# Last attention's output norm: the exponential's table loaded behind the square root, the residual one unit later

## The chip, the cores and the metric

The kernel runs on one NeuronCore of one Trainium2 chip. The metric is the device time of one launch in microseconds (us), the median of three runs. Engines are named as the profile names them: PE is the matrix engine (PEld its weight loads), DVE the vector engine, ACT the scalar engine (activation functions from a loaded table), POOL the general-purpose engine, SP the engine that issues most DMAs. Each works through its own instruction list in order; semaphores tie the lists together.

## The reference, cut to what matters

A stack of four attention and four feed-forward layers on x (2 x 1024 rows of 256). The change lies in the last attention. There the 1024 normalised rows of a batch are the queries, and the 77 context rows together with those 1024 rows are keys and values: 16 heads of width 64, 1101 keys.

```python
sim = jnp.einsum('bhid,bhjd->bhij', q, k)
attn = jax.nn.softmax(sim, axis=-1)
out = jnp.einsum('bhij,bhjd->bhid', attn, v)
out = out.transpose(0, 2, 1, 3).reshape(b, m, INNER)
out = jnp.einsum('bne,ed->bnd', out, Wout)
return layer_norm(out, g_o, b_o)      # rsqrt(var + 1e-5), then gain and bias
...
x = x + jnp.tanh(g_xattn[3]) * _L3_xattn_ref(...)
```

The output of the attention is projected, normalised over its 256 columns (the output norm) and added to x (the residual). The layer behind it (stage 7 in the kernel) normalises x again and runs a small network over it.

## The kernel before

Stages 0 to 7 run one after the other; stage 6 is the last attention, stage 7 the last feed-forward layer. Stage 6 is a software pipeline written out by hand: every engine has its own loop over units `u` (0 to 127, and a few more to drain), and the order of the calls in the body of that loop is the order of the engine's work.

A unit is one pair of heads for 128 queries. Unit 8n+j is query tile j of head pair n; head pairs 0 to 7 are the first batch, 8 to 15 the second. Two units make a group g = u // 2 of 256 queries. What happens to unit u:

- PE: `scores(u)`, which waits until both exponentials of unit u-1 are done, because the scores lie in one set of PSUM banks. Then `ctx_turn(u-1)` turns the 77 context columns of the unit before. In even units `sums_turn` spreads the reciprocal sums of the group before, and pieces of the next head pair's projections follow. In odd units `weigh(g)` multiplies the weights of group (u-3)//2 with the values.
- DVE: the maxima of the scores (L2513 to L2521), then, after ACT's exponentials, two 32x32-block transposes (L2529). In odd units the reciprocal of the sums (L2534). At the start of an even unit it copies out what `weigh` made (L2510).
- ACT: copies out `ctx_turn` (L1776) and `sums_turn` (L1780), runs the two exponentials of the unit (L1791, each waiting for DVE's maximum, L1790) and in even units copies out the pieces (L1736 to L1752).
- POOL and DMAs move the transposed blocks to where `weigh` reads them.

Eight groups end a row block: when g % 32 is 28 to 31, the last head pair of a batch is done for 256 queries, and the output can be projected. This happens in the even units u = 2g + 4: units 60, 62, 64, 66 for the first batch, 124, 126, 128, 130 for the second. In such a unit

- PE runs `project(g)` (L1238) at the end of the unit, 16 matmuls into one bank;
- DVE runs `normed(g)` (L2465) at the end of the unit: mean and variance of the projected rows, variance plus epsilon (L2475), and rows less mean times gain into a buffer `s6_z[g % 2]` (L2477);
- ACT waits for that and runs the square root (L1800). Square root and exponential are not in one table, so a table load stands in front of the square root and another in front of the next exponential;
- DVE runs `added(g)` (L2481) at the end of the next, odd unit: reciprocal (L2487), rows times reciprocal added to x (L2489), and statistics of the new x for stage 7 (L2493, L2496).

After the last `added` come the variances for stage 7 (L2555), a square root on ACT (L1807), the normalised rows, the GELUs of stage 7 (L1815) and its second matrix layer, for which PE turns the rows (L1293).

The banks 5 to 7 of PSUM go round: a PE step that writes one of them waits (`free_bank`, L1177) until the step three before it in that rotation has been copied out. So the pieces of an even unit wait for the copy L2510 of that unit, and so does `project` where there are no pieces (from unit 120 on).

Of the kernel before, what the change touches and what calls it, by code (L numbers as in the profile page):

```python
# [13 lines left out]
ACT = mybir.ActivationFunctionType  # L14
# [5 lines left out]
NT = T // P  # L20
# [31 lines left out]
def build(nc, A, out, stages=ALL_STAGES):  # L52

    ctx = ExitStack()
    with ctx:
        def sb(name, shape, dt=F32):
            return ctx.enter_context(nc.sbuf_tensor(name, shape, dt))
# [26 lines left out]
        small = sb("small", [P, 640])  # L84
        zero = sb("zero_row", [P, DX])
# [3 lines left out]
        def cut(region, at, *shape, rows=P, dt=F32):  # L89

            n = int(np.prod(shape))
            words = n if dt == F32 else n // 2
            v = region[0:rows, at:at + words]
            if dt != F32:
                v = v.bitcast(dt)
            if len(shape) == 2:
                v = v.rearrange("p (a b) -> p a b", a=shape[0])
            if len(shape) == 3:
                v = v.rearrange("p (a b c) -> p a b c", a=shape[0], b=shape[1])
            return v  # L100
# [10 lines left out]
        s0_kfs = cut(AR, 8192, NG, B * C)  # L111
        s0_vo = cut(AR, 8192 + 2464, B, NF, D)
        vo_t = cut(WO, 0, 4, 8, D, rows=C)
        ln_bias, sqrt_cell = cut(small, 320, NT), cut(small, 141, 1)
        s4_wk = cut(WE, 0, KD, H * DH)
        s4_wv = cut(WE, 2048, KD, H * DH)
        s4_wqt = cut(WE, 4096, 8, D)
# [263 lines left out]
        for u in range(NU + 5):  # L381
            even = u % 2 == 0
# [21 lines left out]
        def r6_bank(key):  # L404

            return 5 + r6_no[key] % 3

        def copied(eng, key):

            eng.wait_ge(*r6_sb[key])  # L410
# [1008 lines left out]
        def _(act):  # L1419
# [309 lines left out]
            def stage6():  # L1729
                tr = tr_no[6]  # L1730
                act.wait_ge(w_in[6], 16 * 7)
                act.wait_ge(ln_var, ln_no[6] + 2)
                act.activation(lnsd[:, 8:NT], lnve[:, 8:NT], ACT.Sqrt).then_inc(ln_std, 1)
                act.wait_ge(ln_nb, half_no[6] + 1)

                def piece(n, j, bank):  # L1736

                    kind, lo, hi = PIECES[j]
                    if kind == "q":
                        return act.activation(s6_q[n % 2][:, lo:hi], PS[:, bank, :], ACT.Copy, scale=DH ** -0.5)  # L1740
                    if kind == "k":
                        return act.activation(s6_k[n % 2][:, lo:hi], PS[:, bank, 0:hi - lo], ACT.Copy)
                    full = min(hi, 8) - lo
                    last = act.activation(s6_v[n % 2][:, lo:lo + full].rearrange("p a n -> p (a n)"), PS[:, bank, 0:full * P], ACT.Copy)
                    if hi == NKT:
                        last = act.activation(s6_v[n % 2][0:C, 8], PS[0:C, bank, full * P:full * P + P], ACT.Copy)
                    if lo == 0:
                        if n < 2:
                            act.wait_ge(z6_in, 1)
                        act.activation(s6_kx[n % 2][0:64, 0], PS[0:64, bank, 2 * P:2 * P + C], ACT.Copy)  # L1750
                        last = act.activation(s6_kx[n % 2][64:P, 1], PS[64:P, bank, 2 * P:2 * P + C], ACT.Copy)
                    return last  # L1752

                def filled(key):

                    act.wait_ge(r6_mm, r6_no[key] + 1)
                    return r6_bank(key)

                for j in range(0, 8, 2):
                    if j < 4:  # L1760
                        for t in range(8 + 2 * j, 12 + 2 * j):
                            act.activation(XN[:, t, :], X[:, t, :], ACT.Identity, bias=ln_bias[:, t:t + 1], scale=lnrs[:, t:t + 1]).then_inc(ln_xa, 1)
                    act.wait_ge(c6_mm, j + 1)
                    piece(0, j, j).then_inc(c6_sb, 1)
                for u in range(NU + 5):
                    even = u % 2 == 0
                    n, j = u // 8 + 1, u % 8
                    if u - 1 in N7:
                        t = N7[u - 1]
                        bank = filled(("n", t))  # L1770
                        act.activation(XNT[:, :, t * P:(t + 1) * P], PS[:, bank, 0:D].rearrange("p (k n) -> p k n", k=KD), ACT.Copy).then_inc(r6_act, 1)
                    if 1 <= u <= NU:
                        v = u - 1
                        g, c0 = v // 2, (v % 2) * P
                        bank = filled(("c", v))
                        act.activation(s6_ptc[g % 2][:, :, c0:c0 + P], PS[0:C, bank, 0:2 * P].rearrange("p (h n) -> p h n", h=2), ACT.Copy).then_inc(r6_act, 1)  # L1776
                    if even and 2 <= u < NU + 2:
                        g = (u - 2) // 2
                        bank = filled(("r", g))
                        act.activation(s6_r[g % 2], PS[:, bank, 0:2 * P], ACT.Copy).then_inc(r6_act, 1)  # L1780
                    if u < NU:
                        g = u // 2
                        if u == 0:
                            for i in range(2):
                                act.wait_ge(ln_tr, 8 * tr + 5 + i)
                                rows_copy6(2 + i, 5 + i)
                        if u >= 2:
                            moved(act, u - 2)
                        for h in range(2):
                            act.wait_ge(a6_mx, 2 * u + h + 1)  # L1790
                            act.activation(s6_p[u % 2][h], s6_sc[h], ACT.Exp, bias=s6_nm[:, u % 2, h:h + 1],  # L1791
                                           accum_out=s6_sm[:, g % 2, 2 * (u % 2) + h:2 * (u % 2) + h + 1]).then_inc(a6_p, 1)
                    if even and n < 16:
                        for i in (j, j + 1):
                            piece(n, i, filled(("w", n, i))).then_inc(r6_act, 1)
                    if even and u >= 4 and (u // 2 - 2) % 32 >= 28:
                        g = u // 2 - 2
                        t = 8 * (g // 32) + 2 * (g % 4)
                        copied(act, ("o", g))
                        act.activation(lnsd[:, t:t + 2], lnve[:, t:t + 2], ACT.Sqrt).then_inc(o6_sd, 1)  # L1800
                    if u == 73:
                        act.wait_ge(ln_var, ln_no[7] + 1)
                        act.activation(lnsd[:, 0:8], lnve[:, 0:8], ACT.Sqrt).then_inc(ln_std, 1)
# [104 lines left out]
        def _(dve):  # L1908
# [533 lines left out]
            def stage6():  # L2442
# [38 lines left out]
                def added(g):  # L2481

                    t = 8 * (g // 32) + 2 * (g % 4)
                    no = 4 * (g // 32) + g % 32 - 27
                    dve.wait_ge(x6_b, 1)
                    dve.wait_ge(o6_sd, no)
                    link(dve.reciprocal(lnrs[:, t:t + 2], lnsd[:, t:t + 2]))  # L2487
                    for i in range(2):
                        last = dve.scalar_tensor_tensor(out=X[:, t + i, :], in0=s6_z[g % 2][:, i], scalar=lnrs[:, t + i:t + i + 1], in1=X[:, t + i, :],  # L2489
                                                        op0=ALU.mult, op1=ALU.add)  # L2490
                    link(last)
                    for i in range(2):
                        last = dve.bn_stats(lnst[:, t + i, :], X[:, t + i, :])  # L2493
                    link(last)
                    for i in range(2):
                        last = dve.bn_aggr(lnmv[:, t + i, :], lnst[:, t + i, :])  # L2496
                    link(last)
# [4 lines left out]
                for u in range(NU + 6):  # L2502
                    even = u % 2 == 0
                    if even and 4 <= u < NU + 4:
                        g = (u - 4) // 2
# [20 lines left out]
                    if u < NU:  # L2526
                        for h in range(2):
                            dve.wait_ge(a6_p, 2 * u + h + 1)
                            dve.transpose(s6_pm[u % 2][:, h], s6_pm[u % 2][:, h]).then_inc(t6_done, 1)  # L2529
                        if not even:  # L2530
                            g = u // 2
                            if g >= 2:
                                dve.wait_ge(r6_mm, r6_no["r", g - 2] + 1)
                            dve.reciprocal(s6_rc[:, g % 2], s6_sm[:, g % 2]).then_inc(a6_rb, 1)  # L2534
                    if even and u >= 4 and (u // 2 - 2) % 32 >= 28:
                        normed(u // 2 - 2)
                    if not even and u >= 5 and ((u - 1) // 2 - 2) % 32 >= 28:
                        added((u - 1) // 2 - 2)
                    if u == 72:
                        row_vars7(0)  # L2540
# [174 lines left out]
```

## Time and profile before

| | us |
|---|---|
| median of 3 runs (2142.63 to 2143.0) | 2142.96 |
| the profiled execution | 2142.78 |
| its span in the trace | 2140.9 |
| PE busy | 1954.5 (91%) |
| DVE busy | 1485.3 (69%) |
| ACT busy | 975.0 (46%) |
| POOL busy | 752.8 (35%) |
| mean granted clock of PE | 0.957 |

Times inside the span are counted from its start; the profiled execution is 1.88 us longer than its span. A busy share is a mean over stages with different limits; what a change in one stage is worth is read from that stage. In a row of a timeline the first number is the start, the second the length, and the bracket at the end is the idle time of the engine in front of it and what ended that. A granted clock of 1.00 is 2.4 GHz, 0.50 is 1.2 GHz; a mean in between is a stretch with both.

### The profile page before, as it was taken

Reading aid. Unit: us, or ns where it says so; the run is one execution under the profiler, and the core shown is the slowest. Engines: PE = TensorE matmul, PEld = TensorE weight load, DVE = VectorE, ACT = ScalarE, POOL = GpSimd, SP = SyncE. Lnnn points to the kernel's source line nnn. Section 1 sums busy time; section 2 is a strip of 40 time slices with the busy share of each in tenths; the row PEclk is TensorE's granted clock in tenths of the full one; section 3 lists DMA queues with packets and bytes.
Section 4 is the critical chain, followed back from the end, with each engine's and each line's share of the span. In section 5 each row is a group of like instructions: output and inputs, shape, how many; then the busy total and the mean of one; then the engine's idle time right before and its main releaser. Section 6 shows DMA issues by size and latency. Waiting matters only on the chain.

```text
span 2140.9 us, 32958 instructions
## 1 busy us (share of the span) xinstructions
PE 1954.5 (91%) x11541; PEld 1319.1 (62%) x11541; DVE 1485.3 (69%) x2932; ACT 975.0 (46%) x2083; POOL 752.8 (35%) x1146
## 2 busy tenths in 40 slices
PE   6997899688799979988879999999989999998899
PEld 3884899434499967874555555555655555554554
DVE  5774111475244458877868999999779999998655
ACT  5662334343012252227855555555445555554445
POOL 1002111002312200000026777777546777777400
PEclk9897899888999999998989999999999999999999
DMA  3703799304299860002002333333213333333201
GB/s 112 203 2 111 268 327 327 113 0 145 97 298 320 284 218 1 1 8 77 1 20 71 81 81 81 81 81 81 63 42 76 78 80 82 80 77 81 51 1 39
DMA packets 191184, 226.85 MB, mean 106 GB/s; under 512 B 28939, under 2 KB 167085, under 8 KB 191021
## 3 DMA queue, kind: packets, MB, share of 16 engines
q1 hardware_dynamic: 183725, 201.98, 32.2%
q0 software_dynamic: 7296, 22.78, 3.2%
q8 instruction: 93, 1.52, 0.3%
q14 instruction: 70, 0.57, 0.1%
HBM read 127.64 MB, written 29.91 MB: 74 GB/s over the span
## 4 chain that ended last, share of the span: by engine, by line
PE 45%; ACT 5%; DVE 4%; issue 1%; ACTq 0%; DVEq 0%
PE ps L641 41%; ACT w_odd L1791 3%; PE ps L1206 1%; PE ps L1207 1%; PE ps L1107 1%; DVE small L2520 1%; ACT L1791 0%; DVE w_odd L2529 0%; DVE small L2404 0%; ACT arena L1780 0%; PE ps L1116 0%; ACT xn_tok L1643 0%; DVE small L2516 0%; DVE arena L2477 0%; DVE lnst L2470 0%
## 5 line engine op out<-in xcount | busy, mean ns | idle before, releaser
L1902 POOL COPY arena<-w_odd 32x512 f32<-32x512 f32 x1024 | 623.7, 609 | 293.0 <-DVE w_odd L2529 240.7
L641 PE MATMUL ps<-arena,w_odd 128*128 128x128 f32 (+4 forms) x2352 | 441.9, 443 | 3.0 <-DVE arena L2196 1.2
L641 PE MATMUL ps<-arena 128*64 128x256 f32 (+4 forms) x3248 | 392.2, 370 | 8.3 <-DVE arena L2327 4.4
L2529 DVE STREAM_TRANSPOSE w_odd<-w_odd 128x1024 f32<-128x1024 f32 x256 | 315.8, 1244 | 25.4 <-ACT w_odd L1791 17.1
L641 PEld LDWEIGHTS ps<-arena 128*64 128x64 f32 (+4 forms) x3248 | 258.3, 155 | 120.1 <-issue 22.5
L1791 ACT ACTIVATE w_odd<-ps,small 128x1101 f32<-128x1101 f32 x256 | 301.0, 1178 | 53.2 <-DVE small L2521 52.2
L641 PEld LDWEIGHTS ps<-arena,w_odd 128*128 128x128 f32 (+3 forms) x2352 | 246.8, 188 | 107.3 <-issue 102.0
L2520 DVE TENSOR_REDUCE small<-ps 128x1 f32<-128x589 f32 (+1 forms) x256 | 253.6, 991 | 16.4 <-PE ps L641 16.4
L1776 ACT ACTIVATE arena<-ps 77x256 f32<-77x256 f32 x128 | 48.6, 379 | 321.8 <-PE ps L1207 321.7
L1886 POOL DMA_INDIRECT token_rows<-arena x62 | 59.9, 965 | 306.4 <-DVE arena L2217 306.4
L641 PE MATMUL ps<-xn_feat,w_even 128*128 128x512 f32 (+1 forms) x352 | 141.2, 533 | 6.1 <-DVE xn_feat L2101 1.9
L1882 POOL DMA_INDIRECT expert_rows_in<-xn_tok,arena x48 | 46.5, 968 | 266.0 <-DVE arena L2180 252.0
L1893 POOL MEMSET w_even<- 128x308 f32 x1 | 0.4, 355 | 343.5 <-DVEq L346 343.5
L1572 ACT ACTIVATE arena<-ps,arena 128x128 f32<-128x128 f32 x184 | 67.3, 367 | 93.2 <-PE ps L641 82.4
L641 PE MATMUL ps<-arena,w_even 128*128 128x256 f32 (+2 forms) x608 | 107.5, 330 | 0.5 <-DVE x_res L1977 0.5
L641 PE MATMUL ps<-w_even,xn_feat 128*128 128x128 f32 (+1 forms) x576 | 100.9, 321 | 3.3 <-DVE out_feat L2510 2.2
L641 PE MATMUL ps<-xn_feat,w_odd 128*128 128x512 f32 x224 | 103.7, 604 | 0.0
L641 PE MATMUL ps<-w_odd,arena 128*128 128x256 f32 (+1 forms) x436 | 101.5, 379 | 0.0
L641 PEld LDWEIGHTS ps<-arena,w_even 128*128 128x128 f32 x608 | 94.6, 192 | 8.5 <-DVE x_res L1977 0.6
L2217 DVE TENSOR_SCALAR arena<-ps,arena 128x256 f32<-128x256 f32 x62 | 30.0, 484 | 96.9 <-PE ps L641 96.9
L1592 ACT ACTIVATE arena<-ps 128x128 f32<-128x128 f32 (+1 forms) x117 | 32.2, 276 | 142.1 <-PE ps L641 139.0
L2516 DVE TENSOR_REDUCE small<-ps 128x1 f32<-128x512 f32 x128 | 88.0, 688 | 10.9 <-PE ps L641 7.7
(397 smaller groups left out, 3016.5 us busy)
## 6 DMA issues: line engine op xcount, KB each, us to landing
arena<-w_odd SPq DMA_DIRECT2D x1024, 64.0 KB
w_odd<-in_s_w SPq DMA_DIRECT2D x32, 1024.0 KB
w_odd<-in_s_wgu SPq DMA_DIRECT2D x30, 704.0 KB
w_even<-in_s_w SPq DMA_DIRECT2D x15, 1024.0 KB
arena<-expert_rows_in SPq DMA_DIRECT2D x62, 130.0 KB
w_odd<-in_s_wd SPq DMA_DIRECT2D x30, 256.0 KB
out_feat<-in_s_wgu SPq DMA_DIRECT2D x10, 704.0 KB, 4.2
expert_rows_in<-zero_row POOLq DMA_DIRECT2D x1, 5070.0 KB, 32.9
```

The costliest lines, as they stand in the source:

```text
L641: return pe.matmul(o, lhsT, rhs, start=start, stop=stop, **kw)
L1572: act.activation(s1_h[q][:, m], PS[:, (M * i + m) % 4, 0:TS], ACT.Gelu, bias=s1_bt[w][:, m:m + 1]).then_inc(per["mu_act", 1], 1)
L1592: act.activation(s3_s[0:rows, u % 2, 0:TS], PS[0:rows, u % 4, 0:TS], ACT.Silu).then_inc(per["mu_act", 3], 1)
L1776: act.activation(s6_ptc[g % 2][:, :, c0:c0 + P], PS[0:C, bank, 0:2 * P].rearrange("p (h n) -> p h n", h=2), ACT.Copy).then_inc(r6_act, 1)
L1791: act.activation(s6_p[u % 2][h], s6_sc[h], ACT.Exp, bias=s6_nm[:, u % 2, h:h + 1], accum_out=s6_sm[:, g % 2, 2 * (u % 2) + h:2 * (u % 2) + ...
L1882: pool.indirect_dma_start(xs_dram[st], bass.IndirectOffsetOnAxis(ap=pos_i[:, j, t:t + 1], axis=0), XNE[:, t, :], None)\
L1886: pool.indirect_dma_start(yt_dram[st], bass.IndirectOffsetOnAxis(ap=es_t[:, i:i + 1], axis=0), mx_y[st][i % 2][:, 0], None)\
L1902: pool.tensor_copy(s6_d[u % 4][32 * j:32 * j + 32, :, 256 * i:256 * i + 256], s6_pm[u % 2][32 * i:32 * i + 32, :, 256 * j:256 * j + 256]). ...
L2217: dve.tensor_scalar(mx_y[st][v % 2][:, j], PS[:, 4 + n % 2, 0:D], es_xg[:, v, 1:2], None, ALU.mult).then_inc(per["md_sb", st], 1)
L2516: dve.tensor_reduce(s6_cm[:, u % 2, 0:1], psf[:, 0:512], AX.X, ALU.max, negate=True)
L2520: link(dve.tensor_reduce(m, s6_rest[h], AX.X, ALU.max, negate=True))
L2529: dve.transpose(s6_pm[u % 2][:, h], s6_pm[u % 2][:, h]).then_inc(t6_done, 1)
```

## The change

Two things, in stage 6 alone. On ACT, each of the eight square roots of the output norm is followed by one exponential of one column (128 x 1) from a row of zeros into a spare cell; nothing reads the cell. On DVE, `added(g)` of the first three groups of each four is called one unit later, in the even unit, in front of `normed(g + 1)`; that of the fourth group stays in the odd unit.

```diff
-        ln_bias, sqrt_cell = cut(small, 320, NT), cut(small, 141, 1)
+        ln_bias, sqrt_cell, exp_cells = cut(small, 320, NT), cut(small, 141, 1), cut(small, 144, 8)
...
                         copied(act, ("o", g))
+                        no = 4 * (g // 32) + g % 4
                         act.activation(lnsd[:, t:t + 2], lnve[:, t:t + 2], ACT.Sqrt).then_inc(o6_sd, 1)
+                        act.activation(exp_cells[:, no:no + 1], zero[:, 0:1], ACT.Exp)
...
+                    if even and u >= 6 and 28 <= (u // 2 - 3) % 32 < 31:
+                        added(u // 2 - 3)
                     if even and u >= 4 and (u // 2 - 2) % 32 >= 28:
                         normed(u // 2 - 2)
-                    if not even and u >= 5 and ((u - 1) // 2 - 2) % 32 >= 28:
+                    if not even and u >= 5 and ((u - 1) // 2 - 2) % 32 == 31:
                         added((u - 1) // 2 - 2)
```

## Rows read from the trace of the kernel before

**Rows 1.** The page, part 4: the chain that ended last, shares by engine.
```profile
PE 45%; ACT 5%; DVE 4%; issue 1%; ACTq 0%; DVEq 0%
```
**Rows 2.** Windows over both places of the output norm: length, busy times, PEclk, DMA.
```profile
1526.00:1612.00 86.00, 74.15 (x434) 48.20 (x434) 66.34 (x136) 37.77 (x66) 34.66 (x56) 1.00 0.18 45
...
1983.00:2054.80 71.80, 64.27 (x329) 42.97 (x327) 44.98 (x107) 21.97 (x36) 24.61 (x40) 0.93 0.16 37
```
**Rows 3.** PE's waits from 1480 to 1620 us: total, times, longest.
```profile
PE ps L641 <- ACT w_odd L1791: 7.5, 5, 2.0
PE ps L641 <- DVE out_feat L2510: 3.2, 3, 1.1
```
**Rows 4.** Timeline of ACT, units 60 and 61.
```profile
1520.01 1.28 ACT L1800 ACT_TABLE_LOAD   x1
1528.33 0.20 ACT L1800 ACTIVATE lnsd<-lnve 128x2 f32<-128x2 f32 x1 [7.04 <-DVE arena L2477]
1528.82 0.38 ACT L1776 ACTIVATE arena<-ps 77x256 f32<-77x256 f32 x1 [0.29 <-PE ps L1207]
1530.37 1.28 ACT L1791 ACT_TABLE_LOAD   x1 [1.17 <-DVE small L2521]
1531.66 1.18 ACT L1791 ACTIVATE w_odd<-ps,small 128x1101 f32<-128x1101 f32 x1
```
**Rows 5.** Timeline of PE, units 61 and 62: weigh, scores, pieces.
```profile
1528.71 4.11 PE L641 MATMUL ps<-arena 128*64 128x256 f32 x36
...
1534.15 0.53 PE L641 MATMUL ps<-w_even,w_odd 128*128 128x154 f32 x2 [1.32 <-ACT w_odd L1791]
...
1538.65 1.16 PE L641 MATMUL ps<-w_even,xn_feat 128*128 128x128 f32 x8 [1.10 <-DVE out_feat L2510]
```
**Rows 6.** Timeline of DVE, units 61 to 63.
```profile
1530.11 0.16 DVE L2521 TENSOR_TENSOR small<-small 128x1 f32<-128x1 f32 x1
...
1535.35 0.13 DVE L2487 RECIPROCAL lnrs<-lnsd 128x2 f32<-128x2 f32 x1
...
1538.17 0.42 DVE L2510 TENSOR_TENSOR out_feat<-ps,arena 128x256 f32<-128x256 f32 x1
...
1548.06 0.76 DVE L2470 BATCH_NORM_STATS2 lnst<-ps 128x6 f32<-128x256 f32 x2 [3.27 <-PE ps L641]
```
**Rows 7.** Timeline of PE, units 126 to 130.
```profile
2002.01 0.53 PE L641 MATMUL ps<-w_even,w_odd 128*128 128x154 f32 x2 [1.76 <-ACT w_odd L1791]
...
2006.93 1.99 PE L641 MATMUL ps<-w_even,xn_tok 128*128 128x256 f32 x8
...
2013.94 0.42 PE L641 MATMUL ps<-w_even,w_odd 128*128 128x154 f32 x2
...
2023.36 0.72 PE L641 MATMUL ps<-ident,small 128*64 128x128 f32 x8 [0.90 <-DVE small L2534]
2026.61 3.75 PE L641 MATMUL ps<-w_even,xn_tok 128*128 128x256 f32 x8 [2.53 <-DVE out_feat L2510]
...
2035.67 4.11 PE L641 MATMUL ps<-arena 128*64 128x256 f32 x36
2040.81 1.99 PE L641 MATMUL ps<-w_even,xn_tok 128*128 128x256 f32 x8 [1.03 <-DVE out_feat L2510]
```
**Rows 8.** Windows on PE's clock in units 126 and 128.
```profile
2002.00:2007.00 5.00, 4.99 (x21) 2.26 (x21) 4.83 (x14) 0.38 (x1) 3.41 (x6) 0.66 0.22 52
...
2026.50:2030.50 4.00, 3.89 (x9) 3.19 (x10) 0.00 (x0) 0.00 (x0) 2.06 (x4) 0.50 0.33 80
```
**Rows 9.** Timeline of DVE, the norm behind unit 126's projection.
```profile
2014.15 0.76 DVE L2470 BATCH_NORM_STATS2 lnst<-ps 128x6 f32<-128x256 f32 x2 [1.50 <-PE ps L641]
```
**Rows 10.** Timeline of ACT, last square root of stage 6 and start of stage 7.
```profile
2050.09 0.20 ACT L1800 ACTIVATE lnsd<-lnve 128x2 f32<-128x2 f32 x1 [12.04 <-DVE arena L2477]
2052.78 0.21 ACT L1807 ACTIVATE lnsd<-lnve 128x8 f32<-128x8 f32 x1 [2.50 <-DVE lnve L2555]
2053.01 1.28 ACT L1815 ACT_TABLE_LOAD   x1
```

## The prediction

> **What bounds the kernel now.** I read the chain of the page first: PE holds most of it, yet ACT and DVE have a few per cent each [rows 1]. So the question is not which engine is busiest but where PE stands still. Windows over the two places that the change touches answer it: in 86 us around units 60 to 68 PE is busy 74.15, so nearly 12 us are idle at a full clock; in the 71.8 us of units 124 on it is busy 64.27, and there the granted clock is only 0.93 [rows 2]. A gain can come from these idle times and from that clock, from nowhere else. PE's list of waits then names the first place's releasers: ACT's exponential (L1791) ends five waits of 7.5 us in all, DVE's copy L2510 three of 3.2 us [rows 3].
>
> The timelines say why. In unit 61 DVE delivers the maximum at 1530.27 [rows 6], and ACT, free since its copy L1776 ended at 1529.20, only then loads the exponential's table: 1.28 us, then the exponential at 1531.66 [rows 4]. PE's `weigh` ended at 1532.82, but the next scores wait for the second exponential until 1534.15 [rows 5]. Behind that, DVE runs `added` from 1535.35 to 1538.17 (2.82 us) in front of L2510 [rows 6], and PE's pieces wait for L2510, 1.10 us [rows 5]. At the end of the same unit DVE stands idle 3.27 us, waiting for the projection [rows 6]. So one step lies where it holds PE up, and there is idle time for it one unit later.
>
> **The load, part by part.** Removed from the path: the load in front of the first exponential of units 61, 63, 65, 67, 125 and 127; rows 4 show one of the six. Added on ACT behind each square root: a load and a one-column activation, say 0.20 like the 128x2 square root [rows 4]. With them ACT has, from 1528.33: square root 0.20, load 1.28, cell 0.20, copy 0.38, together 2.06, so 1530.4 to 1530.5 with the gaps. The maximum allows the exponential at 1530.37. It starts at about 1530.45 instead of 1531.66: 1.2 us. The bounds are 1.28 (the whole load) and 0.9 (the copy and the gaps at twice that). PE takes it all: second exponential and scores come at 1532.95, still just behind the end of `weigh` at 1532.82 [rows 5]. The copy L1776 comes some 1.5 us later; only steps of the next unit need it, and these start after 1536. Six times 1.2 is 7.2 us.
>
> The table moves also at the end, where no exponential follows. Units 128 and 130 now load the exponential's table for nothing, and the square roots behind them need their own again. The one in unit 130 has ACT idle for 12.04 us in front of it, which hides all of that. A square root's load does not wait for its data: the one at 1520.01 ran 8 us ahead of its activation [rows 4]. Behind the last square root (end 2050.29) come load, cell, load: 2.76 and gaps, 2053.1; L1807 now starts at 2052.78 [rows 10]. That is 0.35 late, and L1807 stands ahead of the GELUs. Bounds: 0 (stage 7 hides it) and 1.3 (this load waits for its data, as the exponential's did in rows 4). I take 0.35, because L1807 follows a single wait as L1800 does.
>
> **The residual, part by part.** `added` leaves its place in front of L2510 for the groups that end in units 60, 62, 64 and 124, 126, 128. In the first batch the three waits of 3.2 us go [rows 3]. In unit 128 there are no pieces; `project` itself waits 2.53 us for L2510, after `sums_turn` ended at 2024.08. The reciprocal that releases `sums_turn` is the last step ahead of `added`, so L2510 (0.42) now runs beside `sums_turn` (0.72), and 2.5 us go [rows 7]. In unit 130 `weigh` ends at 2039.78 and `project` starts at 2040.81; with only L2510 between them it starts at 2040.3: 0.5 us. No DMA moves with `added`, and nothing on ACT, POOL or SP waits for it; the square root it needs is a unit old by then.
>
> What hides it in its new place is the projection. L2510 can start 1.2 us after the unit's scores do (1535.35 against 1534.15); from L2510 to the end of the transposes DVE took 6.62 us (1538.17 to 1548.06 less 3.27) [rows 5, 6]. So `added` would end 1.2 + 6.62 + 2.82 = 10.64 us after the scores start. In unit 62 the projection ends 3.4 us (scores and sums) + 9.41 (pieces and projection) = 12.81 after it: 2.2 us to spare, and units 64 and 66 have more or as long pieces. Unit 126 has none: 3.4 + 7.22 (2006.93 to 2014.15) [rows 7, 9] = 10.62, no cover left. I put 0.1 us there; the bounds are 0 and 2.8, all of `added`.
>
> **The clock.** In unit 126 the scores start after 1.76 us without PE work, and the clock then falls: 0.66 on the mean from 2002 to 2007 [rows 8]; scores to projection take 4.92 us, against 3.4 in unit 62 [rows 5, 7]. In unit 128, after three pauses in 5 us, PE runs at 1.2 GHz (0.50) from 2026.5 to 2030.5 [rows 8]; its projection takes 9.06 us where that of unit 126 took 7.01 [rows 7]. After the change the first pause is near 0.55 us, and of the three only the one of 0.9 in front of `sums_turn` stays. That gives 1.5 and 2.05 us if the clock stays up. Bounds: 0 and 3.55 together; pauses up to 2.0 us at the first place left it at 1.00 [rows 2, 3], so length alone does not decide, but shorter pauses are nearer to those.
>
> **The sum.** 7.2 + 3.2 + 2.5 + 0.5 + 1.5 + 2.05 - 0.1 - 0.35 = 16.5 us. The profiled execution took 2142.78 us, 0.18 below the median. Forecast: 2126.3 us.
>
> The Trainium skill (ScalarE: Activation LUTs, "What ACT_TABLE_LOAD costs") speaks against so many switches: beside the load of about 1283 ns it charges each with about 1380 ns of drain. The trace agrees on the load (1.28) and not on the drain: the load at 2053.01 begins 0.02 us after an activation's end, and the exponential follows its load at once [rows 4, 10]. With that drain the six gains of 1.2 would turn into losses of about 0.2.
>
> **The rivals.**
> 1. The clock stays low in units 126 and 128: the sum is 12.95, the time 2129.8. For it: how much activity PE shows around unit 126 is little changed. Against it: the pauses get shorter by two thirds. 0.16.
> 2. A load directly behind an activation costs twice its row: 2.56 instead of 1.28. Then the exponential starts where it does now, 1531.7; 7.2 are lost, the pause of unit 126 and its 1.5 stay, and the two more loads of the tail cost 2.6: 16.5 - 7.2 - 1.5 - 2.6 = 5.2, time 2137.6. Rows 10 speak against it. 0.04.
> 3. The change does not do what it says: the one-column exponential brings no table that the next unit uses, and a load stays at L1791. Only the residual's part is left, 3.2 + 2.5 + 0.5 + 2.05 - 0.1 - 0.35 = 7.8, time 2135.0. It is the same function as the one in the units, so I see no reason for it. 0.04.
> 4. Slower: `added` in front of `normed` on DVE. Should DVE come to `added` only when the projection is done, the norm, the next maxima and the next exponentials stand back by 2.82 us in five units (62, 64, 66, 126, 128), and pauses that long would lower the clock, some 2 us more each: 24 against 12.95 gained, time 2154. It needs the transposes to end 3 us later than counted here in every even unit; it turns into a loss of 0.2% at 4.1 us in each of the five. Against it: even now, with `added` in front, DVE waits 3.27 and 1.50 us for the projections [rows 6, 9]. 0.03.
>
> **How the numbers follow.** The forecast has 0.73. The range takes in rival 1 with the tail's load at 1.3 instead of 0.35 and some lateness in unit 126: up to 2131.4. Downward, all loads at 1.28, no lateness and no tail give 18 us, and one more stretch at the low clock that happens not to fall, 2 us, brings 2122.7. A measurement of this kernel tells about 0.2% (4.3 us) from no change: faster means below 2138.7. Faster: the forecast, rivals 1 and 3, and most of rival 2, less a little for what I don't see: 0.93. Same: 0.04. Slower: 0.03.
>
> **What would show it.** Right: the loads of L1791 gone in all six units and standing behind L1800's square roots; PE's waits for L1791 in units 62 to 68 near 0.1 us but for the one in unit 69 (2.0), which stays because `added` of the fourth group stays; no wait for L2510 in units 62, 64, 66 and 128; a clock of 1.00 from 2000 on; one more load at L1807. Wrong: DVE's norm starting later than the projection ends, POOL's moved blocks holding up the last `weigh` (the DMAs of the last unit still run between 2026.5 and 2030.5 [rows 8], and `weigh` would now come at about that distance behind them), or a clock that falls in other units.

## The result, and the profile after

| | before | changed |
|---|---|---|
| median, us | 2142.98 (six runs, 2139.68 to 2146.25) | 2128.6 (six runs, 2125.51 to 2132.26) |
| profiled execution, us | 2142.78 | 2125.62 |
| its span, us | 2140.9 | 2123.8 |

The ratio is 0.9931, its 95% interval 0.9917 to 0.9945: 14.8 us faster, between 11.8 and 17.8 (the medians differ by 14.4). The forecast was 16.5. In the changed kernel's listing the square root is L1801, the new one-column exponential L1802, DVE's copy L2512 (was L2510), the norm's statistics L2472 (was L2470); in the runs below the numbers shift again by the length of each edit.

The timeline of ACT in units 60 and 61, which answers to [rows 4] (start, length, what, idle time in front and its releaser):

```profile
1517.72 1.28 ACT L1801 ACT_TABLE_LOAD   x1
1526.02 0.20 ACT L1801 ACTIVATE lnsd<-lnve 128x2 f32<-128x2 f32 x1 [7.02 <-DVE arena L2479]
1526.24 1.28 ACT L1802 ACT_TABLE_LOAD   x1
1527.54 0.20 ACT L1802 ACTIVATE small<-zero_row 128x1 f32<-128x1 f32 x1
1527.65 0.36 ACT L1776 ACTIVATE arena<-ps 77x256 f32<-77x256 f32 x1
1528.08 1.18 ACT L1791 ACTIVATE w_odd<-ps,small 128x1101 f32<-128x1101 f32 x1
```

The exponential's load stands behind the square root, and the exponential follows the square root's start after 2.06 us instead of 3.33. DVE in the same units, which answers to [rows 6]:

```profile
1527.80 0.16 DVE L2523 TENSOR_TENSOR small<-small 128x1 f32<-128x1 f32 x1
...
1531.80 0.14 DVE L2536 RECIPROCAL small<-small 128x4 f32<-128x4 f32 x1
1531.85 0.39 DVE L2512 TENSOR_TENSOR out_feat<-ps,arena 128x256 f32<-128x256 f32 x1
...
1538.40 0.12 DVE L2489 RECIPROCAL lnrs<-lnsd 128x2 f32<-128x2 f32 x1
...
1543.46 0.76 DVE L2472 BATCH_NORM_STATS2 lnst<-ps 128x6 f32<-128x256 f32 x2 [2.22 <-PE ps L641]
```

The copy L2512 follows the reciprocal of the sums at once; the residual starts at 1538.40, in time that used to be a wait, and 2.22 us of that wait are left, as forecast (2.2).

PE's waits at the first place, 1480 to 1620 us, which answer to [rows 3] (total, times, longest):

```profile
PE ps L641 <- ACT w_odd L1791: 3.1, 5, 2.0
PE ps L641 <- DVE xn_tok L2512: 1.1, 1, 1.1
```

What is left is one pause each in units 68 and 69, behind the fourth residual, which was not moved, and four short ones. PE at the second place, which answers to [rows 7]:

```profile
1992.27 0.53 PE L641 MATMUL ps<-w_even,w_odd 128*128 128x154 f32 x2 [0.46 <-ACT w_odd L1791]
...
1995.61 1.99 PE L641 MATMUL ps<-w_even,xn_tok 128*128 128x256 f32 x8
...
2002.62 0.42 PE L641 MATMUL ps<-w_even,w_odd 128*128 128x154 f32 x2
...
2009.72 0.34 PE L1206 MATMUL ps<-ident,w_odd 128*77 128x128 f32 x1 [0.35 <-ACT w_odd L1791]
...
2011.06 0.66 PE L641 MATMUL ps<-ident,small 128*64 128x128 f32 x8 [0.89 <-DVE small L2536]
2011.65 1.99 PE L641 MATMUL ps<-w_even,xn_tok 128*128 128x256 f32 x8
...
2018.75 4.11 PE L641 MATMUL ps<-arena 128*64 128x256 f32 x36
2023.39 1.99 PE L641 MATMUL ps<-w_even,xn_tok 128*128 128x256 f32 x8 [0.53 <-DVE out_feat L2512]
...
2037.76 1.06 PE L1293 MATMUL ps<-ident,xn_tok 128*128 128x128 f32 x8 [0.33 <-DVE xn_tok L2567]
```

The wait of 2.53 us in front of the projection at 2011.65 is gone, and its first eight matmuls take 1.99 us, not 3.75. New is the 0.33 at the first turn of stage 7. The load's pause behind the scores of unit 127, 0.35 in the row at 2009.72, was 1.32 before:

```profile
2022.02 0.33 PE L1206 MATMUL ps<-ident,w_odd 128*77 128x128 f32 x1 [1.32 <-ACT w_odd L1791]
```

The clock, in windows (length, busy times, PEclk third from the end), at 1.00 in units 126 and 128 as against [rows 8]:

```profile
1992.00:1997.00 5.00, 4.73 (x26) 2.86 (x27) 4.93 (x10) 1.69 (x5) 3.15 (x6) 1.00 0.21 52
2011.00:2016.00 5.00, 4.94 (x28) 4.28 (x29) 2.63 (x9) 1.67 (x2) 4.58 (x8) 1.00 0.33 79
```

But in unit 69, which the change doesn't touch, it fell:

```profile
1601.00:1605.00 4.00, 4.00 (x12) 1.41 (x11) 2.20 (x5) 0.43 (x2) 2.76 (x5) 0.57 0.20 49
```

### The profile page after: what moved, and what is told of

The parts are those of the page before. It is cut to its first block, busy times and chain, and to the rows that moved or that the text cites. A ratio compares the mean times of both kernels' runs of the same rounds, so it can differ in the third digit from the quotient of the medians.

```text
span 2123.8 us, 32976 instructions
## 1 busy us (share of the span) xinstructions
PE 1947.5 (92%) x11541; PEld 1313.9 (62%) x11541; DVE 1486.3 (70%) x2932; ACT 981.9 (46%) x2095; POOL 755.1 (36%) x1146
## 4 chain that ended last, share of the span: by engine, by line
PE 44%; ACT 6%; DVE 4%; issue 1%; ACTq 0%; DVEq 0%
PE ps L641 41%; ACT w_odd L1791 3%; PE ps L1206 1%; PE ps L1207 1%; DVE w_odd L2531 0%; PE ps L1107 0%; DVE small L2406 0%; ACT L1802 0%; DVE small L2522 0%; ACT out_feat L1700 0%; ACT xn_tok L1643 0%; ACT arena L1780 0%; DVE arena L2479 0%; DVE lnst L2472 0%; PE ps L1116 0%
## 5 line engine op out<-in xcount | busy, mean ns | idle before, releaser
L1791 ACT ACTIVATE w_odd<-ps,small 128x1101 f32<-128x1101 f32 x256 | 301.2, 1178 | 44.6 <-DVE small L2523 43.9
L2522 DVE TENSOR_REDUCE small<-ps 128x1 f32<-128x589 f32 (+1 forms) x256 | 253.6, 991 | 17.4 <-PE ps L641 17.4
```

The source lines that it names most:

```text
L2522: link(dve.tensor_reduce(m, s6_rest[h], AX.X, ALU.max, negate=True))
```

## Where the time went, by stretches

A span differs from run to run also in stages that no edit touches. So I cut every trace at the first matmul of `scores` of a few units (in the timeline of PE, the row with 128x154) and at the first turn of stage 7, and compare stretch with stretch. All in us; e1 to e8 are the runs below.

| kernel | unit 60 starts at | 60 to 68 | 68 to 70 | 70 to 124 | 124 to 127 | 127 to turn | turn to end | 60 to end |
|---|---|---|---|---|---|---|---|---|
| before | 1513.07 | 88.68 | 16.20 | 365.19 | 30.80 | 40.86 | 86.10 | 627.83 |
| before again (e8) | 1511.19 | 88.68 | 17.80 | 365.11 | 30.76 | 40.87 | 86.09 | 629.31 |
| changed | 1510.76 | 80.54 | 17.89 | 365.52 | 27.91 | 35.14 | 86.04 | 613.04 |
| changed again (e7) | 1512.35 | 80.53 | 17.86 | 365.52 | 27.91 | 35.13 | 86.10 | 613.05 |
| load only (e1) | 1512.45 | 83.91 | 17.79 | 365.01 | 28.80 | 39.97 | 86.07 | 621.55 |
| residual only (e2) | 1513.28 | 85.29 | 16.21 | 365.72 | 30.75 | 37.33 | 86.12 | 621.42 |
| longer residual (e3) | 1509.43 | 80.53 | 17.85 | 365.39 | 27.90 | 39.26 | 86.04 | 616.97 |
| fourth residual split (e4) | 1508.46 | 80.52 | 14.13 | 365.91 | 27.90 | 35.12 | 86.06 | 609.64 |
| five cells (e5) | 1509.87 | 80.93 | 16.21 | 364.00 | 27.68 | 37.29 | 86.12 | 612.23 |
| split, no last cells (e6) | 1513.33 | 80.52 | 14.13 | 365.87 | 27.89 | 34.80 | 86.06 | 609.27 |

The 17.1 us between the two profiled spans are then: 8.14 from unit 60 to 68, 2.89 from 124 to 127, 5.72 from there to stage 7, together 16.75; less 1.69 in units 68 and 69, less 0.33 up to unit 124, plus 0.06 at the end; and 2.31 that came before unit 60, where nothing was changed. The second pair of traces (e7, e8) is 16.26 us apart from unit 60 to the end, and 15.1 in its spans.

## The experiments

**e1, the load alone, and e2, the residual alone.** Does the gain lie in both halves, and do they add up? The first edit is e1's, the second e2's; both start from the changed kernel, as do those of e3 to e6.

```diff
-                    if even and u >= 6 and 28 <= (u // 2 - 3) % 32 < 31:
-                        added(u // 2 - 3)
...
-                    if not even and u >= 5 and ((u - 1) // 2 - 2) % 32 == 31:
+                    if not even and u >= 5 and ((u - 1) // 2 - 2) % 32 >= 28:
```
```diff
-                        act.activation(exp_cells[:, no:no + 1], zero[:, 0:1], ACT.Exp)
```

> The one-column exponentials alone; the residual stays in the odd unit as before. My theory: six times 1.2 us and the clock of unit 126 (1.5), less 0.35 at the end, 8.3 us under the kernel before; the load gone from L1791 in the six units and PE's waits for L1791 in units 62 to 68 at 0.1 to 0.3 us, the waits for the copy behind the residual still 1.1 us in units 62, 64, 66 and 2.5 us in unit 128. Rival (a load right behind an activation costs twice its row): no difference from before, within 1 us.

> The residual one unit later alone; no one-column exponentials. My theory: 3.2 + 2.5 + 0.5 + 2.05 - 0.1, 8.1 us under the kernel before; the waits for the copy gone, those for L1791 (1.3 to 1.6 us) still there, the clock of unit 126 still falling, that of unit 128 not. Rival (the wait for the exponential takes the place of the one removed, so that either half alone is worth little): under 3 us, and the two halves far from adding up.

Measured: e1 ratio 0.9978 (0.9967 to 0.9989), median 2136.51; e2 0.9973 (0.9963 to 0.9984), median 2136.76; before, on the same chip, 2142.87. From unit 60 to the end the traces give 6.3 and 6.4 us. But these hold time lost where neither edit acts: 1.6 us in units 68 and 69 of e1, and 0.5 from unit 70 to 124 of e2. The stretches that the edits touch gain 7.7 and 7.0, where 8.3 and 8.1 were expected. Both rivals fall: a load behind an activation costs its row, and at the first place neither half is a wait that the other takes over. There the halves add up exactly: from unit 60 to 68 they save 4.77 and 3.39, together 8.16, and the change saves 8.14.

At the second place they don't add up: from unit 124 to stage 7 2.89 and 3.58, together 6.47, while the change saves 8.61. The rows of e1 say why. In unit 126 the scores started without a pause and the clock stayed at 1.00 (the third number from the end of the first row), but then the projection waited for the copy behind the residual; and in unit 128 the clock still fell, and eight matmuls took 3.65 us:

```profile
1996.00:2001.00 5.00, 3.69 (x25) 1.66 (x21) 4.86 (x12) 1.10 (x4) 3.09 (x5) 1.00 0.19 47
```
```profile
2000.98 1.97 PE L641 MATMUL ps<-w_even,xn_tok 128*128 128x256 f32 x8 [1.19 <-DVE out_feat L2512]
...
2019.73 3.65 PE L641 MATMUL ps<-w_even,xn_tok 128*128 128x256 f32 x8 [2.60 <-DVE out_feat L2512]
```

And in e2, with the load's pauses left, the clock fell in unit 126 as before (0.66 in the window) and in unit 128 too, though no wait for the copy was left there:

```profile
1999.25:2004.25 5.00, 5.00 (x21) 2.03 (x21) 3.69 (x9) 0.38 (x1) 3.42 (x6) 0.66 0.22 52
```
```profile
1999.25 0.53 PE L641 MATMUL ps<-w_even,w_odd 128*128 128x154 f32 x2 [1.64 <-ACT w_odd L1791]
...
2019.39 0.33 PE L1206 MATMUL ps<-ident,w_odd 128*77 128x128 f32 x1 [1.39 <-ACT w_odd L1791]
2020.73 1.12 PE L641 MATMUL ps<-ident,small 128*64 128x128 f32 x8 [0.90 <-DVE small L2535]
2021.78 3.02 PE L641 MATMUL ps<-w_even,xn_tok 128*128 128x256 f32 x8
```

So in these traces 2.1 of the 3.5 us of the clock's share come only with both edits together; I had booked one fall to each. With both edits the clock stayed up in units 126 and 128 in four traces (the changed kernel, e7, e4, e6), and it fell in both units in the two traces of the kernel before.

**e3, a longer residual: what hides it?** Two more pairs of statistics behind each moved residual (they only repeat what is there).

```diff
                         added(u // 2 - 3)
+                        t = 8 * ((u // 2 - 3) // 32) + 2 * ((u // 2 - 3) % 4)
+                        for k in range(2):
+                            for i in range(2):
+                                last = dve.bn_stats(lnst[:, t + i, :], X[:, t + i, :])
+                            link(last)
```

> The changed kernel with two more pairs of row statistics (four of 0.38 us, 1.5 us in all) behind each of the six moved residuals, in front of the norm. My theory (the projection hides it): nothing in units 62, 64, 66, 128 and 130, 1.5 us in unit 126, where there is no cover; 1 to 2 us over the changed kernel, and DVE's idle time in front of the norm 0.7 us in unit 62 where the changed kernel has 2.2. Rival (DVE's work in front of a norm counts in full): 7.5 us over the changed kernel or more.

Median 2128.76, ratio 0.9934 (0.9919 to 0.995): no difference from the changed kernel, but the spread of the runs is larger than what is asked. The stretches decide. Units 60 to 68 take 80.53 us, as without the extra work: it is hidden wholly, and DVE's wait in front of the norm shrinks as expected:

```profile
1539.93 1.54 DVE L2542 BATCH_NORM_STATS2 lnst<-x_res 128x6 f32<-128x256 f32 x4
1542.13 0.76 DVE L2472 BATCH_NORM_STATS2 lnst<-ps 128x6 f32<-128x256 f32 x2 [0.66 <-PE ps L641]
```

From unit 127 to stage 7 the trace is 4.12 us longer. PE's wait behind unit 126's norm grew from 0.35 to 1.77, close to the 1.5 expected, and behind this pause the clock fell, which I had not expected: `sums_turn` took 1.12 us (0.66 in the changed kernel) and the first eight matmuls of the projection 3.78 (1.99).

```profile
2009.62 0.39 PE L1206 MATMUL ps<-ident,w_odd 128*77 128x128 f32 x1 [1.77 <-ACT w_odd L1791]
2010.95 1.12 PE L641 MATMUL ps<-ident,small 128*64 128x128 f32 x8 [0.74 <-DVE small L2536]
2012.01 3.78 PE L641 MATMUL ps<-w_even,xn_tok 128*128 128x256 f32 x8
```

This is the mechanism of the rival on the slower side, at the one unit without cover: 1.5 us of DVE work cost 4.1. It did not act in the other units, as the rival would need.

**e4, the fourth residual split.** The pauses of units 68 and 69 (1.10 and 2.00 us) remain in the changed kernel. Can they be had too?

```diff
+                def part(k):
+                    g, t = 31, 6
+                    if k == 0:
...
+                        link(dve.reciprocal(lnrs[:, t:t + 2], lnsd[:, t:t + 2]))
+                    if k < 2:
+                        link(dve.scalar_tensor_tensor(out=X[:, t + k, :], in0=s6_z[g % 2][:, k], scalar=lnrs[:, t + k:t + k + 1], in1=X[:, t + k, :],
+                                                      op0=ALU.mult, op1=ALU.add))
+                    if 2 <= k < 4:
+                        link(dve.bn_stats(lnst[:, t + k - 2, :], X[:, t + k - 2, :]))
+                    if k == 4:
+                        for i in range(2):
+                            last = dve.bn_aggr(lnmv[:, t + i, :], lnst[:, t + i, :])
+                        link(last)
...
-                    if not even and u >= 5 and ((u - 1) // 2 - 2) % 32 == 31:
-                        added((u - 1) // 2 - 2)
+                    if u == 131:
+                        added(63)
+                    if 67 <= u < 72:
+                        part(u - 67)
```

> The changed kernel with the residual of the first batch's fourth group, which stayed in one piece of 2.8 us at the end of unit 67, cut in five parts at the ends of units 67 to 71. My theory: PE's wait of 1.1 us in unit 68 goes, that of 2.0 us in unit 69 falls below 1, and with it the fall of the clock there: 1.5 to 3.5 us under the changed kernel. Rival (DVE is full in these units, so each part is paid where it stands): no difference from the changed kernel within 0.5 us, with waits of 0.5 us or more in each of units 68 to 72.

Median 2120.47, ratio 0.9908 (0.9893 to 0.9923). Units 68 and 69 take 14.13 us instead of 17.89 (or 16.20 where the clock stays), 70 to 124 0.4 more: 3.4 us from unit 60 to the end. PE's waits from 1480 to 1625:

```profile
PE ps L641 <- ACT w_odd L1791: 2.7, 5, 1.1
```

The wait for the copy is gone; in unit 69 1.09 us remain and in unit 71 0.89 (0.41 in the changed kernel, 0.59 to 0.61 in the traces whose clock stayed in unit 69), so my 'below 1' was missed by a little and the rival is right for a part: 0.3 to 0.5 us of the work is paid where it stands. The median lies 8.1 us under the changed kernel's, more than the traces hold: the two profiled executions are 5.7 us apart, and 2.3 of these come before unit 60, where e4 changes nothing.

**e5, five cells: does ACT or DVE now release the exponential?**

```diff
-                        act.activation(exp_cells[:, no:no + 1], zero[:, 0:1], ACT.Exp)
+                        for k in range(5):
+                            act.activation(small[:, 5 * no + k:5 * no + k + 1], zero[:, 0:1], ACT.Exp)
```

> The changed kernel with five one-column exponentials behind each square root instead of one (own cells; nothing reads them). In the changed kernel a cell and the copy behind it start 0.11 us apart, so four more are 0.45 us on ACT between the load and the next exponential. My theory (ACT's own work, 2.06 us, now releases that exponential, not DVE's maximum): PE's waits for L1791 grow by 0.45 us in units 62, 64, 66, 68, 126 and 128, 2.7 us in all, and more where a pause then lets the clock fall. Rival (ACT has slack there): no wait changes by more than 0.1 us.

Median 2127.5, ratio 0.9938 (0.992 to 0.9955). My theory fell, by size and by cause. The waits of units 64, 66 and 68 went from 0.29, 0.20, 0.20 to 0.39, 0.30, 0.30: 0.1 each, not 0.45, and 60 to 68 is 0.4 us longer.

```profile
1526.91 0.16 DVE L2524 TENSOR_TENSOR small<-small 128x1 f32<-128x1 f32 x1
```
```profile
1526.65 0.57 ACT L1803 ACTIVATE small<-zero_row 128x1 f32<-128x1 f32 x5
1527.13 0.36 ACT L1776 ACTIVATE arena<-ps 77x256 f32<-77x256 f32 x1
1527.39 1.16 ACT L1791 ACTIVATE w_odd<-ps,small 128x1101 f32<-128x1101 f32 x1
```

Four more cells move the copy by 0.37 us (0.48 behind the first cell instead of 0.11). The exponential starts 0.26 us after the copy does; in the changed kernel it started 0.43 after it, and 0.12 after DVE's maximum ended at 1527.96. So there DVE's maximum releases it, and ACT has 0.17 us to spare. With five cells ACT does, 0.2 us later: the exponential starts 0.32 after the maximum's end at 1527.07. PE feels 0.1 of that, because it waits for the second exponential, which follows the first after 1.16 us and not 1.25. In unit 126 PE's wait even fell, from 0.46 to 0.23: in the changed trace a small DVE step ahead of the maxima (L2477) took 0.51 us there, in e5 0.17. Why that step took longer stays open. In unit 128 the clock fell behind this small shift: pauses of 0.45 and 0.90 in e5 against 0.35 and 0.89, and eight matmuls of 3.48 us against 1.99, the granted clock 0.65:

```profile
2007.00:2011.00 4.00, 3.77 (x16) 3.03 (x17) 2.79 (x10) 1.67 (x2) 3.52 (x6) 0.65 0.28 68
```

That is, with 0.7 instead of 0.33 at the first turn, what e5's 37.29 from unit 127 on holds. Its 16.21 in units 68 and 69 is a clock that stayed.

**e6, the split without the last two cells.**

```diff
-                        act.activation(exp_cells[:, no:no + 1], zero[:, 0:1], ACT.Exp)
+                        if g < 62:
+                            act.activation(exp_cells[:, no:no + 1], zero[:, 0:1], ACT.Exp)
```

> The kernel with the fourth residual split in five, and without the one-column exponentials of the last two groups, behind which no exponential follows. My theory: PE's wait of 0.32 us in front of the first turn of stage 7 goes, because ACT then holds the square root's table there; 0.3 us under the split kernel, too little for the medians, to be seen in the trace. Rival: the wait stays, it was not ACT's loads.

Median 2124.08, ratio 0.9914 (0.9899 to 0.9929). PE's wait at the first turn of stage 7 is gone from the list, and from unit 127 to the turn it takes 34.80 instead of 35.12: the 0.32 were ACT's loads. e4 and e6 are the fastest kernels of the study, by their ratios 18 to 20 us under the one before; the medians don't tell which of the two is faster, the traces favour e6 by 0.4 us.

**e7 and e8, the changed kernel and the one before a second time.**

> The changed kernel a second time, for its trace alone. My theory: from the scores of unit 60 to those of unit 68 80.5 us and from unit 124 to unit 127 27.9 us within 0.1, as in its first trace; what differs from run to run lies in stages 0 to 5 (a microsecond or two in where unit 60 starts) and in whether the clock falls after a pause (unit 69, unit 128). Rival: the gained stretches themselves vary by a microsecond or more.

> The kernel before a second time, for its trace alone. My theory: 88.7 us from unit 60 to unit 68 within 0.1, and from unit 124 to unit 127 29 to 31, by whether the clock falls after the pause of 1.76 us in unit 126. Rival: the stretches vary by a microsecond or more also where the clock stays.

2127.16 and 2142.43 us. The stretches that were changed repeat within 0.04 us (table). What varies is where unit 60 starts, 1508.46 to 1513.33 over the ten traces, in stages that all of them share; units 70 to 124 (364.00 to 365.91), where PE has pauses of 2.8 to 3.0 us in units 121 and 123; and unit 69. There the kernel before shows the same pause of 1.99 us in both traces, and the clock stayed in one and fell in the other (0.66, 1.6 us longer). First the first trace, then e8:

```profile
1611.17 0.53 PE L641 MATMUL ps<-w_even,w_odd 128*128 128x154 f32 x2 [1.99 <-ACT w_odd L1791]
```
```profile
1611.00:1616.00 5.00, 4.83 (x32) 2.63 (x34) 4.77 (x8) 2.07 (x6) 3.25 (x6) 1.00 0.22 52
```
```profile
1609.29 0.53 PE L641 MATMUL ps<-w_even,w_odd 128*128 128x154 f32 x2 [1.99 <-ACT w_odd L1791]
```
```profile
1609.00:1614.00 5.00, 4.71 (x16) 1.87 (x18) 3.74 (x8) 1.40 (x6) 3.14 (x6) 0.66 0.21 51
```

So the 1.69 us that the changed kernel's first trace loses in unit 69 need not be its doing: the kernel before loses as much in one of its two traces, and e5, which has the one-column exponentials, keeps the clock there. Both traces of the changed kernel lose it; how often each kernel does, two traces can't tell. What decides whether the clock falls behind one and the same pause is left open.

## Why the prediction was right, point by point

The direction, the place and the mechanism held. Of the signs, the loads are gone from all six units and stand behind the square roots, the waits for the copy are gone in units 62, 64, 66 and 128, and the clock is 1.00 from 2000 to 2040. The waits for L1791 in units 62 to 68 are 0 to 0.29 us, where 0.1 was said. One sign of being wrong did appear, a clock that falls in another unit, 69; e8 shows the same fall without the change. Term by term, in the order of the sum, forecast and what the changed trace shows:

| term | forecast | measured | from |
|---|---|---|---|
| load out of six units | 7.2 | 7.06 | 4.77 (e1, units 60 to 68); 18.87 to 17.56 from unit 124 to 126; 8.08 to 7.10 from the scores of 127 to the turn behind it |
| waits for the copy, units 62 to 66 | 3.2 | 3.37 | 8.14 less 4.77 |
| wait for the copy, unit 128 | 2.5 | 2.66 | 3.25 to 0.59 from `sums_turn` to the projection |
| wait for the copy, unit 130 | 0.5 | 0.50 | 5.14 to 4.64 from `weigh` to the projection |
| clock, unit 126 | 1.5 | 1.58 | 4.92 to 3.34 from the scores to the projection |
| clock, unit 128 | 2.05 | 1.96 | 9.06 to 7.10 from the projection to `weigh` |
| norm late in unit 126 | -0.1 | -0.06, held in the first row | 0.21 to 0.27 behind the scores' start |
| loads at the end | -0.35 | -0.38 | 13.99 to 14.37 from the last projection to the turn, 0.33 of it the wait |
| sum | 16.5 | 16.75 | as in the table of stretches |

Three steps came out right with a wrong or lucky reason. First, I let ACT's 2.06 us release the exponential in the odd units; e5 shows that DVE's maximum does, 0.17 us behind. That the two are so close is why the 1.2 came out the same. Second, the clock: I asked only whether each pause gets shorter, and gave each fall to one edit. e1 and e2 show that in unit 126 the copy (L2510 in the kernel before) takes over as the wait when the clock alone recovers, and that in unit 128 the clock still fell while the load's pause of 1.4 us stood; and in e5 it fell with 0.1 us more of pause, in one trace. The 3.55 us of the clock were therefore a less certain part of the sum than their 0.16 of doubt said. The argument that pauses up to 2.0 us leave the clock at 1.00 rested on a window that ends 0.8 us behind the longest of them; the clock stayed there in that trace, but fell behind the same pause in e8. Third, the cover in unit 126: 10.64 against 10.62 was forecast, and in the trace the residual's last step ends at 2002.86 with the norm at 2002.89, no wait between them. e3 shows what stood behind that: 4.1 us for 1.5 of work.

The range was built from the clock and the tail. Its lower end has a slip: with all loads at 1.28, no lateness and no tail the terms add up to 17.4, not 18, so that end would be 2123.3; the measured median lies inside with either. What the range left out is the spread before unit 60, 5 us over ten traces: the changed kernel's own six runs reach from 2125.51 to 2132.26, and one of them lies above the range that holds the median. The median is 2.3 us over the forecast although the changed stretches gained all of the 16.5; its six runs and those of before differ by more than that among themselves, and the profiled one, from which the table is read, is the second fastest of the six.

The drain that the Trainium skill (ScalarE: Activation LUTs, "What ACT_TABLE_LOAD costs") adds to each load, about 1380 ns, shows in none of these traces: in the changed one the load begins 0.02 us after the square root ends (1526.22 and 1526.24) and the cell follows it at once (1527.52 and 1527.54). The length that the Trainium skill gives there for the load, about 1283 ns, agrees with 1.28.

## What to carry to other kernels

In this kernel a table load came with the first activation that needed the table. A one-column activation placed where ACT waited anyway moved the 1.28 us load out of the chain for 0.11 to 0.2 us of ACT's time, and PE gained 1.0 to 1.3 us each time. A step that is not urgent belongs beside the longest work of the engine that would otherwise wait for it, and the idle time in front of the next wait, less the step's length, says beforehand how much room is left. Where that room is nothing, as in unit 126, a little more work can cost a fall of the clock as well. Compare traces by stretches between fixed instructions, not by their spans, when the edit is worth less than the run-to-run spread.

## What the runs showed of the hardware that was not expected

- PE's clock can fall or stay behind one and the same pause: 1.99 us in unit 69 of the kernel before, 1.00 in one trace and 0.66 in the other. In unit 128 pauses of 0.35 and 0.89 us left it at 1.00, 0.45 and 0.90 in e5's one trace did not (0.65 from 2007 to 2011). In units 69, 126 and 128 a fall cost 1.5 to 2.9 us.
- Back-to-back one-column activations start 0.09 to 0.11 us apart, though each is listed with 0.20.
- A stretch of 80 us with hundreds of instructions on five engines repeats within 0.02 us where the clock stays.
